# A two-layer stream on one core: the last item's router placed ahead of its latent products, and all its latent scores between expert tiles

## What was changed

In the last stage, item 7's router is worked through on VectorE as soon as its logits are there, up to the table of tiles, and ahead of most of the latent products; TensorE's rank products go ahead of the shared key. Item 7's first four pairs of heads (scores, keys and queries of groups 1 and 2, values 0, turn 0) leave the stage and become jobs between expert tiles, 43 jobs in place of 25. Item 6's last values, turns and output product move within the last stage. For each expert tile SyncE issues the fetch of the rows ahead of both weights (except for tile 0), waits for item 7's attention output at tile 25 in place of 17, and loads what is kept for the end at tiles 28 to 58, half a load at a time. At the end VectorE does the last addition in place of GpSimd, and ScalarE issues the final stores in place of SyncE. Within all stages some of VectorE's and ScalarE's steps of the local attention change their order (`square_sums` is cut off from `rotary_parts`, `local_exp` of u = 2 goes ahead of `local_turned`).

```diff
@@ ring_d_jobs
             if s.lat and u == 5:
-                j += [("rt", b), ("lat", b), ("kr", b)] if s.last else [("lat", b), ("kr", b), ("rt", b)]
+                j += [("rt", b), ("lat", b), ("rank", b), ("kr", b)] if s.last else [("lat", b), ("kr", b), ("rt", b)]
             if s.lat and u == 5:
                 j += head(b, 0)
             if s.last and u == 6:
-                j += [("rank", b)]
-            if s.last and u in (6, 8):
-                j += head(b, u // 2 - 2)
-            if s.lat and 6 <= u < 10:
+                j += [("lo", b - 1, 0), ("lo", b - 1, 1)]
+            if s.lat and not s.last and 6 <= u < 10:
                 j += [("sc", b, u - 6, 0), ("sc", b, u - 6, 1)]
-            if s.lat and u == 10:
+            if s.lat and u == 10 and not s.last:
                 j += [("aTM", b, 0)]
...
-ALONE = 15
+ALONE = 23
...
-    return ([("kc", LAST, 3), ("lq", LAST, 3), ("av", LAST, 1)] + sc(4) + sc(5) + [("aTM", LAST, 1)] + sc(6) + [("av", LAST, 2)] + sc(7)
+    return (sc(0) + [("kc", LAST, 1), ("lq", LAST, 1)] + sc(1) + sc(2) + [("av", LAST, 0)] + sc(3)
+            + [("kc", LAST, 2), ("lq", LAST, 2), ("aTM", LAST, 0), ("kc", LAST, 3), ("lq", LAST, 3), ("av", LAST, 1)] + sc(4) + sc(5) + [("aTM", LAST, 1)] + sc(6) + [("av", LAST, 2)] + sc(7)
             + [("aTM", LAST, 2), None, ("av", LAST, 3), ("aTM", LAST, 3), ("attnT", LAST, 0), ("attnT", LAST, 1), ("lo", LAST, 0), ("lo", LAST, 1)])
...
@@ SyncE, expert tiles
             def fetch(u):
+                r = sp.value_load(row_i[0:1, u:u + 1], min_val=0, max_val=E * REG)
+                if u >= NX:
+                    sp.wait_ge(y_out[u % NX], 16 * (u // NX))
+                if u:
+                    sp.dma_start(m_xin[:, u % NX, :], S["rows"][bass.ds(r, P), :]).then_inc(x_in[u % NX], 16)
                 e = sp.value_load(ex_i[0:1, u:u + 1], min_val=0, max_val=E - 1)
                 if u >= NW:
                     sp.wait_ge(up, u - NW + 1)
                 sp.dma_start(m_w1[u % NW], I["m_w1"][bass.ds(e * P, P), :]).then_inc(w1_in[u % NW], 16)
-                r = sp.value_load(row_i[0:1, u:u + 1], min_val=0, max_val=E * REG)
+                if u >= NW:
+                    sp.wait_ge(dn, u - NW + 1)
+                sp.dma_start(m_w2[u % NW], I["m_w2"][bass.ds(e * P, P), :]).then_inc(w2_in[u % NW], 16)
                 if u == 0:
                     for k in range(TOPK):
                         sp.wait_ge(scattered[k], 16 * NT * B)
                     sp.wait_ge(zero_in, 16 * (E + 1))
-                if u >= NX:
-                    sp.wait_ge(y_out[u % NX], 16 * (u // NX))
-                sp.dma_start(m_xin[:, u % NX, :], S["rows"][bass.ds(r, P), :]).then_inc(x_in[u % NX], 16)
-                if u >= NW:
-                    sp.wait_ge(dn, u - NW + 1)
-                sp.dma_start(m_w2[u % NW], I["m_w2"][bass.ds(e * P, P), :]).then_inc(w2_in[u % NW], 16)
+                    sp.dma_start(m_xin[:, 0, :], S["rows"][bass.ds(r, P), :]).then_inc(x_in[0], 16)
             for u in range(NTILES):
-                if u == 17:
+                if u == 1:
+                    sp.wait_ge(outD, doneD["lo", LAST - 1, 1])
+                    sp.dma_start(S["s2"][LAST - 1], s2).then_inc(s2_kept, 16)
+                if u == 25:
                     sp.wait_ge(outD, doneD["lo", LAST, 1])
                     sp.dma_start(S["s2"][LAST], s2).then_inc(s2_kept, 16)
+                fetch(u)
+                if u == 28:
                     sp.wait_ge(s2_kept, 16 * B)
                     sp.wait_ge(x1_kept, 16 * B)
-                fetch(u)
-                if u >= 20 and u % 4 == 0 and u // 4 - 5 < B:
-                    i = u // 4 - 5
+                i = u // 4 - 7
+                if 0 <= i < B and u % 4 == 0:
                     sp.dma_start(m_kept[2 * i], S["x1"][i].rearrange("p t c -> p (t c)")).then_inc(kept_in, 16)
+                if 0 <= i < B and u % 4 == 2:
                     sp.dma_start(m_kept[2 * i + 1], S["s2"][i].rearrange("p t c -> p (t c)")).then_inc(kept_in, 16)
...
@@ SyncE, the end
                 for k in range(TOPK):
                     sp.dma_start(m_acc[b % 6][:, k], acc_v[k, b]).then_inc(acc_in[b], 16)
-                if b >= 3:
-                    sp.wait_ge(total, b - 2)
-                    sp.dma_start(out_v[b - 3], m_kept[2 * (b - 3)].rearrange("p (t c) -> p t c", t=NT)).then_inc(stored, 16)
-            for b in range(B - 3, B):
-                sp.wait_ge(total, b + 1)
-                sp.dma_start(out_v[b], m_kept[2 * b].rearrange("p (t c) -> p t c", t=NT)).then_inc(stored, 16)
...
@@ TensorE
                     if s.last and u == 6:
-                        ranks(b)
-                    if s.last and u in (6, 8):
-                        keys_queries(b, u // 2 - 2)
-                    if s.lat and u == 9:
+                        turn_attention(b - 1)
+                        latent_output(b - 1, 0)
+                        latent_output(b - 1, 1)
+                    if s.lat and u == 9 and not s.last:
                         latent_values(b, 0)
-                    if s.lat and 6 <= u < 10:
+                    if s.lat and not s.last and 6 <= u < 10:
                         latent_scores(b, u - 6, (0, 1))
...
@@ ScalarE
+                    if s.ahead and u == 2:
+                        local_exp(k + 1, u)
                     if s.ahead and 2 <= u < 2 * NT + 2:
                         local_turned(k + 1, u - 2)
...
-            for b in range(B):
-                act.wait_ge(both, b + 1)
-                nc.scalar.activation(m_acc[b % 6][:, 0], m_acc[b % 6][:, 0], ACT.Silu).then_inc(silu, 1)
+            for b in range(B + 2):
+                if b < B:
+                    act.wait_ge(both, b + 1)
+                    nc.scalar.activation(m_acc[b % 6][:, 0], m_acc[b % 6][:, 0], ACT.Silu).then_inc(silu, 1)
+                if b >= 2:
+                    w = b - 2
+                    act.wait_ge(total, w + 1)
+                    act.dma_start(out_v[w], m_kept[2 * w].rearrange("p (t c) -> p t c", t=NT)).then_inc(stored, 16)
...
@@ GpSimd
-            for b in range(B):
-                pool.wait_ge(m_gated, b + 1)
-                nc.gpsimd.tensor_tensor(m_kept[2 * b], m_kept[2 * b], m_kept[2 * b + 1], ALU.add).then_inc(total, 1)
...
@@ VectorE
+            def square_sums(b, t):
                 dve.wait_ge(outA, doneA["qk", b, t])
                 nc.vector.tensor_reduce(ssq[:, t, :], heads(sq[:, t % 2, :], 16), AX.X, ALU.add).then_inc(ssq_rdy, 1)
...
                     if s.last and u == 5:
                         router_logits(b)
-                    if s.lat and u == 5:
-                        latent_in(b)
-                        shared_key(b)
-                    if s.lat and u == 5 and not s.last:
-                        router_logits(b)
-                    if s.last and u == 5:
                         router_probabilities(b)
                         router_pick(b, 0)
                         router_pick(b, 1)
                         router_weights(b)
-                    if s.lat and u == 5:
-                        keys_queries(b, 0)
-                    if s.last and u == 6:
+                        latent_in(b)
                         router_ranks(b)
                         router_rows(b)
                         row_ends(b, 0)
                         row_ends(b, 1)
...
+                        tile_table()
+                        shared_key(b)
+                        keys_queries(b, 0)
...
-                    if s.last and u == 8:
-                        tile_table()
...
                     nc.vector.tensor_tensor(m_kept[2 * w + 1], m_kept[2 * w + 1], m_acc[w % 6][:, 0].rearrange("p t c -> p (t c)"), ALU.mult).then_inc(m_gated, 1)
+                    dve.wait_ge(m_gated, w + 1)
+                    nc.vector.tensor_tensor(m_kept[2 * w], m_kept[2 * w], m_kept[2 * w + 1], ALU.add).then_inc(total, 1)
```

More of the change, by code:

```diff
@@ L125, in ring_a_jobs @@
                 j += [("av", b - 1, 2)]
-            if s.behind and c == (5 if s.last else 3):
+            if s.behind and c == 3 and not s.last:
                 j += [("av", b - 1, 3)]
@@ L142, in ring_a_jobs @@
                 j += [("PT", k + 1, u - 2)]
-            if s.last and u == 2:
-                j += [("attnT", b - 1, 0), ("attnT", b - 1, 1)]
+            if s.last and u == 1:
+                j += [("av", b - 1, 3)]
             if s.prep and u == 2:
@@ L150, in ring_a_jobs @@
                 j += [("lv", b, 0), ("lv", b, 1)]
-            if s.lat and u == 9:
+            if s.last and u == 6:
+                j += [("attnT", b - 1, 0), ("attnT", b - 1, 1)]
+            if s.lat and u == 9 and not s.last:
                 j += [("av", b, 0)]
@@ L194, in ring_d_jobs @@
         for u in range(2 * NT + 3):
-            if s.lat and 6 < u < 11:
+            if s.lat and not s.last and 6 < u < 11:
                 j += [("sc", b, u - 7, 2)]
@@ L200, in ring_d_jobs @@
                 j += [("O", k + 1, u - 3)]
```

(84 more changed lines are left out.)

98 lines of the change are left out of this document (46 added, 52 removed).

## What the kernel has to compute

```python
x = L0_attn_x
xn = _layernorm(x, axis=-1)
s = _L0_attn_ref(xn, ...)            # retention
g = _silu(_L0_ffn_ref(xn, ...))      # local attention + gated network, two layers
x = x + s * g
xn = _layernorm(x, axis=-1)
s = _L1_attn_ref(xn, ...)
g = _silu(_L1_ffn_ref(xn, ...))
x = x + s * g

# _L1_attn_ref: 16 heads, latent width 64
c_q, c_kv = x @ W_DQ, x @ W_DKV
Q = concat(c_q @ W_UQ, rope(c_q @ W_QR))
K = concat(c_kv @ W_UK, rope(x @ W_KR))
V = c_kv @ W_UV
scores = clip(Q @ K.T, -80, 80), causal
attn = softmax(scores / sqrt(24)) @ V
return attn @ W_O

# _L1_ffn_ref: 8 experts, top 2
probs = softmax(x @ gate_w)
topw, topi = top_k(probs, 2); topw = topw / topw.sum()
out = sum over experts: cw * (gelu(x @ w1_i) @ w2_i)
```

## Baseline

| | |
|---|---|
| time, median of 3 | 2946.49 us |
| the profiled execution's own time | 2950.02 us |
| its span | 2947.9 us |
| TensorE matmul busy | 2737.2 us (93%) |
| VectorE busy | 1551.8 us (53%) |
| ScalarE busy | 1229.0 us (42%) |
| GpSimd busy | 1067.1 us (36%) |
| chain that ended last | PE 75%, DVE 9%, DMA 6%, POOL 4%, issue 3% |
| HBM read, written | 210.81 MB, 44.11 MB |

### Profiler output for the unedited kernel

One profiled execution on the slowest core, in us unless ns is written; L12 is line 12 of the kernel. 1 busy time (PEld: TensorE's weight loads), 2 busy tenths in 40 slices (PEclk: granted clock), 3 DMA queues, 4 the chain that ended last, 5 costly groups with the idle time before them and its releaser, 6 DMA issues.

```text
span 2947.9 us, 41979 instructions
## 1 busy us (share of the span) xinstructions
PE 2737.2 (93%) x15582; PEld 1848.3 (63%) x15582; DVE 1551.8 (53%) x3722; ACT 1229.0 (42%) x2281; POOL 1067.1 (36%) x734
## 2 busy tenths in 40 slices
PE   6999999999999999999999999999988899999992
PEld 4575756666575656556555555555554588888992
DVE  6555566565655547576767666676754420000004
ACT  4444444535344444444544445454543241222221
POOL 5424243443424244353535444453532221111113
PEclk8999999999999999999999999999989799999996
DMA  3000000000001012001010101010100467999896
GB/s 138 11 17 24 26 22 33 15 26 15 25 23 48 26 42 67 15 4 51 4 51 4 51 4 51 4 51 4 40 22 29 183 250 286 337 339 351 326 325 207
DMA packets 85907, 261.83 MB, mean 89 GB/s; under 512 B 10668, under 2 KB 49916, under 8 KB 67020
## 3 DMA queue, kind: packets, MB, share of 16 engines
q1 hardware_dynamic: 79228, 241.38, 22.6%
q0 software_dynamic: 6480, 17.77, 1.6%
HBM read 210.81 MB, written 44.11 MB: 86 GB/s over the span
## 4 chain that ended last, share of the span: by engine, by line
PE 75%; DVE 9%; DMA 6%; POOL 4%; issue 3%; SPq 2%; ACT 2%; POOLq 0%; DVEq 0%; ACTq 0%
PE s_pD L710 21%; PE s_pA L710 18%; PE s_pD L1164 7%; PE s_pA L1149 6%; PE s_pA L760 3%; PE s_pD L864 3%; PE s_pA L769 3%; PE s_pD L782 3%; DMA s_w_w<-rows_s 3%; DVE s_pairs L1746 2%; PE s_pA L749 1%; DMA s_z<-s_cur 1%; PE s_pA L874 1%; POOL s_qk L1479 1%; DVE s_qk L1648 1%
## 5 line engine op out<-in xcount | busy, mean ns | idle before, releaser
L1479 POOL TENSOR_TENSOR s_qk<-s_qk,s_rrec 128x1024 f32<-128x1024 f32 (+1 forms) x128 | 221.0, 1726 | 589.6 <-DVE s_rrec L1654 589.5
L710 PE MATMUL s_pA<-s_w_wqkv,s_curT 128*128 128x512 f32 x768 | 353.7, 601 | 5.6 <-ACT s_curT L1194 3.7
L710 PEld LDWEIGHTS s_pA<-s_w_wqkv,s_curT 128*128 128x128 f32 x768 | 142.3, 191 | 176.2 <-issue 162.7
L1218 ACT ACTIVATE s_qk<-s_qk,s_mx 128x256 f32<-128x256 f32 (+1 forms) x512 | 240.1, 473 | 24.9 <-DVE s_mx L1648 24.0
L1746 DVE TENSOR_SCALAR s_pairs<-s_pD 128x1024 f32<-128x1024 f32 (+1 forms) x192 | 193.6, 1039 | 105.8 <-PE s_pD L864 105.5
L2105 DVE COPY s_w_wo<-s_pD 128x256 f32<-128x256 f32 x71 | 30.1, 423 | 412.8 <-PE s_pD L1135 412.8
L1569 POOL DMA_INDIRECT acc_s<-s_w_w,s_sq x71 | 68.6, 966 | 470.8 <-ACT s_w_w L1421 463.5
L1473 POOL TENSOR_TENSOR s_rinv<-s_ssq,s_half 128x16 f32<-128x16 f32 x64 | 222.8, 3482 | 0.0
L710 PE MATMUL s_pD<-s_zT,s_w_w 128*120 128x512 f32 (+1 forms) x384 | 190.2, 620 | 20.0 <-DVE s_pairs L1688 20.0
L864 PE MATMUL s_pD<-s_mixer 32*128 32x512 f32 (+3 forms) x1024 | 184.0, 476 | 24.9 <-DVE s_pairs L1746 21.7
L1438 POOL TENSOR_TENSOR s_rs<-s_ve,s_half 128x4 f32<-128x4 f32 x40 | 41.0, 1026 | 440.1 <-DVE s_ve L1610 439.4
(11 more groups left out here) (269 smaller groups left out, 5777.6 us busy)
## 6 DMA issues: line engine op xcount, KB each, us to landing
s_qkT<-in_m_w SPq DMA_DIRECT2D x48, 1024.0 KB, 5.3
s_v_tm<-in_m_w SPq DMA_DIRECT2D x24, 1024.0 KB
s_rot<-in_m_w SPq DMA_DIRECT2D x24, 1024.0 KB, 6.4
s_w_wqkv<-in_m_w SPq DMA_DIRECT2D x23, 1024.0 KB
s_qk<-in_m_w SPq DMA_DIRECT2D x23, 1024.0 KB, 5.6
s_w_w<-rows_s SPq DMA_DIRECT2D x71, 129.0 KB
s_cur<-in_x SPq DMA_DIRECT2D x8, 512.0 KB, 3.6
xn_s<-s_cur SPq DMA_DIRECT2D x8, 512.0 KB, 2.6
```

Source lines behind the costliest of these rows:

```text
L710: last = nc.tensor.matmul(out, lhs(c), rhs(c), start=(c == 0), stop=(c == n - 1))
L1218: last = nc.scalar.activation(pi, pi, ACT.Exp, scale=-1.0, bias=mx[:, u, i:i + 1], accum_out=rsum[:, u, i:i + 1])
L1479: nc.gpsimd.tensor_tensor(pi, pi, rrec[:, u, :].unsqueeze(2).broadcast_to((P, 4, 256 - lo)), ALU.mult).then_inc(p_rdy, 1)
```

## On the chip

New time over old: 0.9756, so faster.

The changed kernel takes 2875.55 us (median of four runs, 2873.48 to 2877.2) against 2946.47 us: 71 us less, a ratio of 0.9756 with a 95% interval of 0.9739 to 0.9773. The direction was forecast, the size was not: 2916 us in a range of 2896 to 2937.

What follows compares the result with a forecast made beforehand. The prediction took TensorE to bound the kernel except at the seam between last stage and expert tiles, mid-tiles and at the end; -22 + 17 - 14 - 8 - 3 = -30 us gave 2916 us, range 2896 to 2937.

Steps and rivals of the forecast that it cites:

- the term of the reordered steps: In all stages: the reordered steps act where TensorE is already busy 95% of the time, -3 us, uncertain to either side.
- The seam: Between last stage and expert tiles: router first brings ranks about 7 us earlier, first tile near 2303 us, -22 us.
- The moved work: Between expert tiles: twelve rounds of scores with keys, values and turns move to where TensorE is busy, +17 us.
- The middle: Within the expert tiles: rows fetched first, later attention-output store and halved loads remove most of two waits, -14 us.
- The end: After the tiles: freed loads leave VectorE's 24 operations as the limit, in place of GpSimd's addition and a load, -8 us.

## Review

### Why the prediction was right in direction and wrong in size

**Main cause.** The change took 71 us off 2946 us, and by the spans 42.3 of 76.1 us lie ahead of the last stage, in reordered steps of VectorE and ScalarE. Put into the kernel before alone, those two orders (the square sum and scaling behind the first gated product; the third exponential ahead of the copy that waits for the down projection) let the last stage begin 39.7 us earlier and took 34 us off the time by the medians, and each alone let it begin 16.7 and 23.1 us earlier.

**The step that failed** is the term of the reordered steps: "TensorE is already busy for 95% of the time: -3 us". They brought 42.3 us. 95% is a mean over 2200 us and leaves 115 us of idle time, and busy time itself shrinks when the clock rises: of the 42.3 us, 28.5 us are less idle time and 13.8 us less busy time for the same 11333 matmuls. A list of TensorE's waits over all stages, which the prediction did not draw on, shows 22.7 us behind the gated product and 17.8 us before the second turned probabilities, 40.5 us in two rows, the first mostly in the six long stages of the second layer, the second in nearly every stage. The two rows are 2.8 and 4.7 us after the change.

**Why these waits were there.** VectorE and ScalarE work in order. VectorE's gated product, which frees the bank for TensorE's next product, stood behind a square sum (1.22 us) and a scaling that waited for a GpSimd power (0.41 us of waiting, 3.35 us of scaling), so TensorE stood up to 3.5 us in a long stage. ScalarE waited for the down projection with nothing to do, and then an exponential stood ahead of the copies that free TensorE's next bank: 1.39 us in each retention stage. In both cases the engine had other work that it could have done first.

**The clock is the second part of it.** In the six long stages the granted clock was 0.97 of full speed before and 0.99 after. With the waits not removed but filled with redundant products, 21.6 us of work more, the last stage began 17.3 us earlier all the same, and TensorE's busy time there rose by 2.4 us only: some 19 us had been lost at the lower clock. The change itself got 10.7 us of that back: the same work of TensorE in the long stages took 849.74 us in place of 860.44, and the other 18.0 of the 28.7 us that they became shorter were idle time. A wait of 3 us can thus cost more than 3 us where the clock falls after it. That does not make its removal worth more than its length every time: with the square sum and scaling moved alone, 19.9 us of this wait went and 6.2 us of busy time, and the last stage began 16.7 us earlier, as other waits grew. In the retention stages, where the wait was 1.39 us and the clock of a whole stage read 1.00, each stage gained those 1.4 us and no more.

**Not every one of these reorderings gains by itself.** With ScalarE's exponential moved alone the kernel became 0.3% slower (0.14% to 0.46%): 1.1 us was gained in each retention stage and 10.1 us was lost in the long ones, where a tanh that waits for the down projection stood ahead of it. Together with that tanh cut in two and the reciprocal moved ahead, it gave its 23.1 us; which of the two helps the long stages is not shown.

**The seam was right in size; its cause is shown only in part.** The step was that a router worked first brings its ranks 7 us and the first tile 22 us earlier. From the router's product to the ranks 7.7 us passed in place of 14.3, as the step had it, and the last stage up to the first rows was 23.4 us shorter. But 5.8 us of that lie ahead of the router's product (87.6 in place of 93.4 us from the beginning of the stage). Behind it the time to the first rows fell by 17.6 us and TensorE's busy time by 17.5 us, as the scores that moved between the tiles left this stretch. The forecast counted that move only as a cost in the tiles. No run moved the router or the scores alone, so how the 23.4 us divide between them stays open; the move and the seam together gave -23.4 + 16.8 = -6.6 us, where -22 + 17 = -5 us were forecast.

**The moved work was right.** It was put at 17 us. With the moved work but the old order of the fetch, the tiles took 585.3 us in place of 568.5, 16.8 us more, and TensorE was busy for 16.8 us more in them.

**The middle was right in cause and near in size.** The step was -14 us by rows that no longer queue behind a weight and by the later wait for the last attention output. With the rows put second again, 14.5 us of waits between tiles came back and the tiles took 17.3 us longer (585.3 against 568.0 us). The first tile began 4.0 us earlier, though, as the changed kernel fetches the rows of tile 0 behind both of its weights, so that the whole kernel took 13.6 us more. SyncE's wait of 7.8 us for the landing of the last attention output, before, is gone after, but that this or the halved loads had a share is not shown: with both in place the waits for rows were back.

**The end was right.** It was put at -8 us, with VectorE's 24 operations as the limit, and gave 9.9 us (54.2 to 44.3 us). VectorE was busy for 28.3 of the 31.5 us from its first operation at the end to its last. How much of the gain is the addition on VectorE (1.22 us against GpSimd's 2.35 us) and how much the loads that no longer stand behind a total was not taken apart.

**What stays open.** 2.6 us of the 42.3 us ahead of the last stage are not in the two orders, and the seam and the end were not taken apart by runs.

### What to carry to other kernels

Where a change reorders steps that recur in every stage, list the waits of the bounding engine over all stages and add them up: a share of 95% can hide two waits that are worth 40 us. For each, ask which engine frees what is waited for, and whether that engine stands at a slow partner just before; the freeing step goes first, and a step that waits for the bounding engine itself goes behind work that is ready. Check what the moved step now stands behind in the other kinds of stages, and count a wait on TensorE together with the clock it costs afterwards: here 13.8 of 42.3 us were busy time.

### What the runs showed of the hardware

More work made the kernel faster: 48 redundant matmuls in the place of six waits of about 3 us, 21.6 us of work, took the granted clock of the long stages from 0.97 to 0.99 and brought the last stage 17.3 us forward, as much as taking the wait away by a better order (16.7 us, clock 0.98). The time fell by 9 us (6 to 13 us by the interval). The 129 KB of rows of a tile cost TensorE 14.5 us of waits between the tiles when issued behind 1 MB of weights, and nothing there when issued ahead of them, at nearly the same traffic (301 and 308 GB/s). Eight additions moved from GpSimd to VectorE left VectorE's busy time at the end as it was (28.94 us with 16 operations, 28.32 us with 24): its operations that began during one of GpSimd's had taken 2.3 to 3.4 us in place of 1.2 us.
